# A feed-forward stage and an eight-block pipeline, joined into one program with overlapping chunks

## Chip, cores and metric

The kernel runs on one core of a Trainium2 chip. The metric is device time in microseconds of one execution, the median of several runs. All work is in float32 unless a tile is marked bf16. The engines are PE (TensorE, matmuls), DVE (VectorE), ACT (ScalarE), POOL (GpSimd) and SP (SyncE, which here only issues DMAs).

## What is computed

A residual stream of 4096 tokens of width 128 passes through four stages: attention over heads inside each token with a layer norm, a gated feed-forward (the part that is moved), eight linear-attention blocks, and a mixture of experts with a final norm. Cut to what the change touches:

```
# stage B, after the first attention and norm; weights are int32 / 127
gate, up = x @ wg.T, x @ wu.T                 # hidden 384
x = layernorm(silu(gate) * up @ wd.T + x)

# eight blocks
for i in range(8):
    Q = elu(x @ Wq[i] + bq[i]) + 1;  K = elu(x @ Wk[i] + bk[i]) + 1
    V = x @ Wv[i] + bv[i]
    KV = sum over the sequence of K * V;  Ks = sum over the sequence of K
    a = gelu((Q * KV / (Q * Ks + 1e-6)) @ Wo[i] + bo[i])
    x = ln(a + x) * s1[i] + t1[i]
    f = gelu(gelu(x @ W1[i] + b1[i]) @ W2[i] + b2[i])
    x = ln(f + x) * s2[i] + t2[i]

# then: x0 = output of stage B; x = layernorm(x0 + x); router, top 8 of 64 experts, shared expert, sum, norm
```

The sums over the sequence run over 512 tokens, which is one chunk, so that each chunk passes through the blocks by itself.

## The kernel before, in words

The stream lies transposed in SBUF as `k.xt`, 128 partitions by 4096 tokens, and is worked on in 8 chunks of 512 tokens (`NC`, `CH`). The program has three parts one behind another, each a `Block` with one hand-ordered instruction list per engine: `stage_a` (attention), `stage_b` (feed-forward) and `stage_cd` (blocks, routing, experts, sum). Between two parts all engines meet at a barrier, and the semaphores of the part that ended are cleared. Engines run in order, and a wait holds up all that is queued behind it on its engine.

`stage_b` is software-pipelined over steps s = 0 to 11. In step s, chunk s gets its projections: for each of three hidden tiles j a gate matmul (L497) and an up matmul (L500), each into two alternating banks (0/1 and 2/3), ACT applies silu (L526), DVE multiplies (L546). Chunk s-1 gets the down projection (L510, bank 4, three matmuls) and the residual sum (DVE, L554). Chunk s-2 is transposed forward (L426, bank 5) for the norm's statistics (DVE L433 to L438), POOL makes the reciprocal root (L444, L446), DVE normalises (L453). Chunk s-3 is transposed back (L462, bank 6) and ACT writes it to `k.xt` (L530), which is signalled by `x_ready`. Chunk s-4 is copied by POOL to `k.xt0` (L564), where it is kept for the sum after the blocks.

`stage_cd` is pipelined over 64 items, n = 8 * block + chunk, one step per item. The lags are: 0 query, key and value projections (L784 to L788, banks 0 to 2), with exp on ACT (L978, L981) and min, add and products on DVE (L1146 to L1220); 1 the normaliser 1/z as exp(-ln) on ACT (L986, L989), product with it on POOL (L1379), output projection (L859, bank 3), gelu on ACT (L1032), residual sum on POOL (L1404); 2 the first norm (L426 and L462 in banks 6 and 7, DVE L1204 to `k.xt`); 3 W1 (L754, four matmuls in banks 4 and 5) with gelu (L957); 4 W2 (L829, bank 3) with gelu (L1011) and the sum on POOL (L1396); 5 the second norm. Exp/Ln and gelu are in different ACT tables, so that each step has two table loads (L973 at its start, L991 before the gelus). A float32 matmul is two instructions of TensorE.

`stage_cd` and `stage_b` share the helpers `norm_fwd` (L426), `norm_stats` (L433 to L438), `norm_rstd` (L444, L446), `norm_apply` (L453) and `norm_back` (L462), and `load_block`, which SP uses to fetch one block's weights.

Of the kernel before, what the change touches and what calls it, by code (L numbers as in the profile page):

```python
# [5 lines left out]
F32 = mybir.dt.float32  # L6
# [7 lines left out]
P = 128  # L14
# [451 lines left out]
def stage_b(nc, k, a):  # L466


    with ExitStack() as ctx:
        sb = lambda n, s, t=F32: ctx.enter_context(nc.sbuf_tensor("b_" + n, s, t))  # L470
        sem = cleared_later(nc, ctx, "b_")
        w = sb("w", [P, 3 * HIDDEN])
        sg, h = sb("sg", [P, 2, CH]), sb("h", [P, 2, NJ, CH])
        w_done = sem("w_done")
        gate_done, up_done, silu_done, h_done, down_done = map(sem, "gate_done up_done silu_done h_done down_done".split())
        copied = sem("copied")
        ps = k.ps
        L = Norm(nc, ctx, sem, "b_ln", ps[5], ps[6], k.eps5)
        out_done = k.x_ready
        block = ctx.enter_context(nc.Block())  # L480
        DEPTH = 4
        at = lambda c: slice(c * CH, (c + 1) * CH)

        @block.sync
        def _(sp):
            load_block(sp, k, a, 0)

        @block.tensor
        def _(pe):
            pe.wait_ge(w_done, 1)  # L490
            for s in range(NC + DEPTH):
                if s < NC:
                    for j in range(NJ):
                        m = NJ * s + j
                        if m >= 2:
                            pe.wait_ge(silu_done, m - 1)
                        pe.matmul(ps[m % 2][:], w[:, j * P:(j + 1) * P], k.xt[:, at(s)], start=True, stop=True).then_inc(gate_done, 1)  # L497
                        if m >= 2:
                            pe.wait_ge(h_done, m - 1)
                        pe.matmul(ps[2 + m % 2][:], w[:, HIDDEN + j * P:HIDDEN + (j + 1) * P], k.xt[:, at(s)],  # L500
                                  start=True, stop=True).then_inc(up_done, 1)
                if 0 <= s - 2 < NC:
                    norm_fwd(pe, k, L, s - 2, s - 2)
                if 0 <= s - 1 < NC:
                    c = s - 1
                    if c >= 1:
                        pe.wait_ge(L.y_ready, c)
                    for j in range(NJ):
# [985 lines left out]
```

## Time and profile before

| | us |
|---|---|
| median of 3 runs (lowest to highest) | 1289.62 (1289.04 to 1290.75) |
| the profiled execution, its own time | 1290.79 |
| its span, first to last instruction | 1289.1 |

| engine | busy us | share of the span |
|---|---|---|
| PE | 1189.2 | 92% |
| DVE | 992.3 | 77% |
| ACT | 830.7 | 64% |
| POOL | 693.7 | 54% |

Stage A runs from the start to about 184 us of the span, stage B from 185 to 266.5, the block pipeline from 267.3 to about 1080, and routing, experts and the sum fill the rest. A share of busy time is a mean over these stages; the change touches the time from 185 to some 340 us alone. PEclk in a stretch is the granted clock of TensorE as a fraction of full speed, which is 1.00 at 2.4 GHz and 0.50 at 1.2 GHz.

### The profile page before, as it was taken

The page shows a single profiled execution, that of the slowest core. Times are in us where ns is not written, and L with a number is a line of the kernel's source. Part 1 is how long each engine was busy: PE and PEld are TensorE (multiplying, and loading weights), DVE is VectorE, ACT ScalarE, POOL GpSimd, SP SyncE. Part 2 cuts the span into 40 slices and gives each one's busy share as a digit, 9 for nine tenths or more (in the row PEclk, how much of TensorE's full clock was granted, in tenths as well). Part 3 has the DMA queues.
Part 4 walks back from the last instruction along what each step waited for, and adds up shares of the span by engine and source line. Part 5 has one row for each costly group of instructions (what it writes and reads, how often), then busy time and mean ns, then how long its engine had stood idle before and what let it go on. Part 6 is the DMA issues. An engine that isn't in the chain of part 4 may idle for free. (4 is left out here: it accounts for less than half of the span.)

```text
span 1289.1 us, 19319 instructions
## 1 busy us (share of the span) xinstructions
PE 1189.2 (92%) x5225; PEld 719.6 (56%) x5225; DVE 992.3 (77%) x3345; ACT 830.7 (64%) x1342; POOL 693.7 (54%) x848
## 2 busy tenths in 40 slices
PE   6999979958999999999999999999999997579867
PEld 5888854423545455545544555555455554458867
DVE  6999945646888888888888888888888877856446
ACT  2444432247778787887887887878878875535335
POOL 4887840224555545545455455454554576647775
PEclk9999989969999999999999999999999999769669
DMA  2000000040000200200200200200200020336553
GB/s 92 2 1 2 2 26 1 0 155 1 1 1 10 81 1 2 90 0 1 90 1 1 91 1 1 91 1 1 97 1 1 1 82 1 59 82 196 157 181 91
DMA packets 41881, 54.52 MB, mean 42 GB/s; under 512 B 13573, under 2 KB 31463, under 8 KB 41776
## 3 DMA queue, kind: packets, MB, share of 16 engines
q1 hardware_dynamic: 34608, 41.49, 10.0%
q0 software_dynamic: 7168, 11.81, 3.1%
q8 instruction: 44, 0.72, 0.2%
q14 instruction: 61, 0.50, 0.1%
HBM read 39.37 MB, written 24.66 MB: 50 GB/s over the span
## 5 line engine op out<-in xcount | busy, mean ns | idle before, releaser
L754 PE MATMUL bank<-xt,wf 128*128 128x512 f32 x512 | 241.0, 593 | 1.5 <-ACT c_second L957 1.5
L957 ACT ACTIVATE c_second<-bank,wf 128x512 f32<-128x512 f32 x256 | 175.6, 688 | 95.9 <-PE bank L754 82.6
L829 PE MATMUL bank<-c_second,wf 128*128 128x512 f32 x512 | 230.2, 592 | 0.0
L453 DVE TENSOR_SCALAR c_third<-bank,c_ln_mv,c_ln_rstd 128x128 f32<-128x128 f32 x512 | 174.6, 404 | 18.4 <-POOL c_ln_rstd L446 13.8
L433 DVE BATCH_NORM_STATS2 c_ln_st<-bank 128x6 f32<-128x128 f32 x512 | 114.0, 285 | 74.5 <-PE bank L426 74.5
L829 PEld LDWEIGHTS bank<-c_second,wf 128*128 128x128 f32 x512 | 97.0, 190 | 120.5 <-issue 120.5
L754 PEld LDWEIGHTS bank<-xt,wf 128*128 128x128 f32 x512 | 92.1, 190 | 94.0 <-issue 93.2
L446 POOL TENSOR_TENSOR c_ln_rstd<-c_ln_var,mhalf 128x4 f32<-128x4 f32 x128 | 132.4, 1034 | 10.0
L1379 POOL TENSOR_TENSOR c_first<-c_first 128x512 f32<-128x512 f32 x64 | 81.0, 1265 | 101.6 <-ACT c_first L989 101.6
L1396 POOL TENSOR_TENSOR c_third<-c_third,xt 128x512 f32<-128x512 f32 x64 | 81.9, 1280 | 75.3 <-ACT c_third L1011 75.3
L1404 POOL TENSOR_TENSOR c_third<-c_third,xt 128x512 f32<-128x512 f32 x64 | 81.4, 1271 | 64.5 <-ACT c_third L1032 64.5
L444 POOL TENSOR_TENSOR c_ln_var<-c_ln_mv,eps 128x4 f32<-128x4 f32 x128 | 27.3, 213 | 140.0 <-DVE c_ln_mv L438 140.0
L426 PEld LDWEIGHTS bank<-ident,c_third 128*128 128x128 f32 x512 | 58.8, 141 | 58.5 <-issue 45.3
L1167 DVE TENSOR_SCALAR c_first<-c_first 128x512 f32<-128x512 f32 x64 | 87.1, 1361 | 0.8 <-ACT c_first L981 0.8
L426 PE MATMUL bank<-ident,c_third 128*128 128x128 f32 x512 | 79.3, 278 | 8.2 <-POOL c_third L1404 5.1
L973 ACT ACT_TABLE_LOAD x65 | 83.4, 1283 | 2.6 <-PEq L157 1.5
L462 PEld LDWEIGHTS bank<-ident,c_third 128*128 128x128 f32 x512 | 62.0, 141 | 40.5 <-issue 36.6
L991 ACT ACT_TABLE_LOAD x65 | 83.4, 1283 | 1.1
L462 PE MATMUL bank<-ident,c_third 128*128 128x128 f32 x512 | 77.9, 275 | 6.5 <-DVE c_third L453 6.4
L784 PE MATMUL bank<-xt,wqkv 128*128 128x512 f32 x128 | 67.9, 613 | 3.3 <-PEq L157 2.3
L859 PE MATMUL bank<-c_first,c_wo_kv 128*128 128x512 f32 x128 | 66.5, 601 | 4.4 <-POOL c_first L1379 4.4
L216 PE MATMUL bank<-ident,a_prod 128*128 128x128 f32 x512 | 63.7, 279 | 7.3 <-issue 4.4
(223 smaller groups left out, 2523.9 us busy)
## 6 DMA issues: line engine op xcount, KB each, us to landing
contrib<-zeros SPq DMA_DIRECT2D x32, 512.0 KB, 5.0
c_first<-in_wgu SPq DMA_DIRECT2D x32, 192.0 KB
c_first<-in_wd SPq DMA_DIRECT2D x32, 96.0 KB
wf<-in_w SPq DMA_DIRECT2D x8, 258.0 KB, 2.9
wf<-in_w SPq DMA_DIRECT2D x8, 256.5 KB, 2.9
xt<-in_xt SPq DMA_DIRECT2D x8, 256.0 KB, 5.2
rows<-base SPq DMA_DIRECT2D x8, 256.0 KB, 4.4
out<-c_third SPq DMA_DIRECT2D x32, 64.0 KB, 1.6
```

The costliest lines, as they stand in the source:

```text
L426: mm = pe.transpose(L.fwd[:, j * D:(j + 1) * D], L.y[:, c % 2, j * D:(j + 1) * D], k.ident[:])
L433: st = dve.bn_stats(L.st[:, j, :], L.fwd[:, j * D:(j + 1) * D])
L446: pool.tensor_tensor(L.rstd[:, c % 2, :], L.var[:], k.mhalf[:], ALU.pow).then_inc(L.rstd_done, 1)
L453: ts = dve.tensor_scalar(L.xn[:, c % L.ring, j, :], L.fwd[:, j * D:(j + 1) * D], L.mv[:, j, 0:1], L.rstd[:, c % 2, j:j + 1], ALU.subtract, ...
L462: mm = pe.transpose(L.back[:, j * D:(j + 1) * D], L.xn[:, c % L.ring, j, :], k.ident[:])
L754: pe.matmul(b_h[j % 2][:], k.wf1[:, g % 2, j * P:(j + 1) * P], k.xt[:, at(c)], start=True, stop=True).then_inc(hp_done, 1)
L829: mm = pe.matmul(b_g[:], k.wf2[:, g % 2, j * D:(j + 1) * D], h[:, c % 2, j, :], start=j == 0, stop=j == NF - 1)
L957: act.activation(h[:, c % 2, j, :], b_h[j % 2][:], ACT.Gelu_apprx_tanh, bias=k.wf1[:, g % 2, FF + j:FF + j + 1]).then_inc(hg_done, 1)
L973: act.preload_act_table_set(EXP_LN_SET)
L991: act.preload_act_table_set(GELU_SET)
L1167: dve.tensor_scalar(ek[:], ek[:], 1.0, None, ALU.min).then_inc(ekmin_done, 1)
L1396: pool.tensor_tensor(L2.y[:, c % 2, :], g2[:], k.xt[:, at(c)], ALU.add).then_inc(L2.y_ready, 1)
```

## The change

`stage_b` goes. Its steps become steps -4 to 7 of the block pipeline (`stage_bcd`), with `HEAD = 4` and `chunk(s, lag) = s + 4 - lag`: four steps with feed-forward work alone, then four in which chunks 4 to 7 get their projections while chunks 0 to 3 go through the first block, then the tail of the feed-forward. The barrier between the two parts goes. The feed-forward now uses the block pipeline's banks: gate has bank 4 alone and up bank 5 alone (two each before), down shares bank 3 with Wo and W2, the transposes share banks 6 and 7 with both block norms, and there are waits that keep the users of a bank apart. Weights and scratch lie over tiles that the routing uses later (`side`, `fourth`, `fifth`, `sixth`).

```diff
-def stage_cd(nc, k, a):
+def stage_bcd(nc, k, a):
...
+        HEAD = 4
+        chunk = lambda s, lag: s + HEAD - lag if 0 <= s + HEAD - lag < NC else None
...
+        fw = side[:].rearrange("p c j w -> p (c j w)")[:, 0:3 * HIDDEN]
+        fh = fourth[:].rearrange("p (r j w) -> p r j w", r=2, j=NJ)
+        fs = pair(part(sixth, 0, 2))
+        B = Norm(nc, ctx, sem, "c_ffn", b_fwd, b_back, k.eps5, xn=quad(part(fifth, 2, 2)), y=pair(part(fifth, 0, 2)))
...
         def _(pe):
+            def gate_up(c, j):
+                m = NJ * c + j
+                if m >= 1:
+                    pe.wait_ge(fsilu_done, m)
+                pe.matmul(b_h[0][:], fw[:, j * P:(j + 1) * P], k.xt[:, at(c)], start=True, stop=True).then_inc(proj_done, 1)
+                if m >= 1:
+                    pe.wait_ge(fh_done, m)
+                pe.matmul(b_h[1][:], fw[:, HIDDEN + j * P:HIDDEN + (j + 1) * P], k.xt[:, at(c)], start=True, stop=True).then_inc(proj_done, 1)
...
-            for s in range(FROM + ROUTE):
+            pe.wait_ge(fw_done, 1)
+            for s in range(-HEAD, FROM + ROUTE):
...
-                    pe.wait_ge(x_ready, n + 1)
+                    if n < NC:
+                        pe.wait_ge(ffn_ready, n + 1)
+                    else:
+                        pe.wait_ge(x_ready, n + 1 - NC)
...
+                if (c := chunk(s, 2)) is not None:
+                    done(pe, L1.xn_done, s, A_N1)
+                    norm_fwd(pe, k, B, c, c)
+                if (c := chunk(s, 0)) is not None:
+                    gate_up(c, 0)
+                if (c := chunk(s, 1)) is not None:
+                    if c >= 1:
+                        pe.wait_ge(B.y_ready, c)
+                    done(pe, g1_done, s, A_WO + 1)
+                    for j in range(NJ):
+                        pe.wait_ge(fh_done, NJ * c + j + 1)
+                        mm = pe.matmul(b_g[:], fw[:, 2 * HIDDEN + j * P:2 * HIDDEN + (j + 1) * P], fh[:, c % 2, j, :], start=j == 0, stop=j == NJ - 1)
+                    mm.then_inc(down_done, 1)
+                if (c := chunk(s, 0)) is not None:
+                    gate_up(c, 1)
+                    gate_up(c, 2)
+                if (c := chunk(s, 3)) is not None:
+                    if c >= 1:
+                        pe.wait_ge(ffn_ready, c)
+                    done(pe, x1_done, s, A_N1 + 1)
+                    done(pe, x_ready, s, A_N2 + 1)
+                    norm_back(pe, k, B, c, c)
...
                 if i := item(s, A_W2):
...
                     done(pe, g1_done, s, A_WO + 1)
+                    if (c_ := chunk(s, 1)) is not None:
+                        pe.wait_ge(B.y_ready, c_ + 1)
...
                 if i := item(s, A_N2):
                     n, g, c = i
                     done(pe, L1.xn_done, s, A_N1)
+                    if (c_ := chunk(s, 2)) is not None:
+                        pe.wait_ge(B.xn_done, c_ + 1)
                     norm_fwd(pe, k, L2, n, c)
                 if i := item(s, A_N1):
...
+                    if (c_ := chunk(s, 3)) is not None:
+                        pe.wait_ge(ffn_ready, c_ + 1)
                     norm_back(pe, k, L1, n, c)
...
         def _(act):
...
+                if (c := chunk(s, 0)) is not None:
+                    if c == 0 or s >= 0:
+                        act.preload_act_table_set(SILU_SET)
+                    for j in range(NJ):
+                        m = NJ * c + j
+                        act.wait_ge(proj_done, 2 * m + 1)
+                        if m >= 2:
+                            act.wait_ge(fh_done, m - 1)
+                        act.activation(fs[:, m % 2, :], b_h[0][:], ACT.Silu).then_inc(fsilu_done, 1)
+                if (c := chunk(s, 3)) is not None:
+                    act.wait_ge(B.back_done, c + 1)
+                    act.activation(k.xt[:, at(c)], b_back[:], ACT.Copy).then_inc(ffn_ready, 1)
-                if s <= N:
+                if 0 <= s <= N:
                     act.preload_act_table_set(GELU_SET)
...
         def _(dve):
...
+                if (c := chunk(s, 2)) is not None:
+                    norm_stats(dve, k, B, c, c)
+                if (c := chunk(s, 0)) is not None:
+                    ffn_hidden(c, 0)
+                if (c := chunk(s, 2)) is not None:
+                    norm_apply(dve, k, B, c, c)
+                if (c := chunk(s, 1)) is not None:
+                    dve.wait_ge(down_done, c + 1)
+                    if c >= 2:
+                        dve.wait_ge(B.fwd_done, c - 1)
+                    dve.tensor_tensor(B.y[:, c % 2, :], b_g[:], k.xt[:, at(c)], ALU.add).then_inc(B.y_ready, 1)
+                if (c := chunk(s, 0)) is not None:
+                    ffn_hidden(c, 1)
+                    ffn_hidden(c, 2)
...
+                    if n < NC:
+                        dve.wait_ge(copied, n + 1)
...
         def _(pool):
...
+                if (c := chunk(s, 2)) is not None:
+                    norm_rstd(pool, k, B, c, c)
...
+                if (c := chunk(s, 4)) is not None:
+                    pool.wait_ge(ffn_ready, c + 1)
+                    pool.tensor_copy(k.xt0[:, at(c)], k.xt[:, at(c)]).then_inc(copied, 1)
```

Besides, `x_ready` counts the blocks alone, block 0's weights are issued by SP at the head of the joined part, and some semaphores are merged (the chain of small DVE instructions behind the routing counts on one semaphore, with a wait behind each).

What the change does to the order is seen on PE. Before, one full step of `stage_b` (L497 gate, L500 up, L510 down) was this:

```order
L497 MATMUL bank0<-xt,b_w 128x512
L500 MATMUL bank2<-xt,b_w 128x512
L497 MATMUL bank1<-xt,b_w 128x512
L500 MATMUL bank3<-xt,b_w 128x512
L497 MATMUL bank0<-xt,b_w 128x512
L500 MATMUL bank2<-xt,b_w 128x512
L426 MATMUL bank5<-ident,b_ln_y 128x128 x4
L510 MATMUL bank4<-b_h,b_w 128x512 x3
L462 MATMUL bank6<-ident,b_ln_xn 128x128 x4
```

and step 2 of the block pipeline, on PE, with the barrier between them, was this:

```order
L426 MATMUL bank6<-ident,c_third 128x128 x4
L784 MATMUL bank0<-xt,wqkv 128x512
L786 MATMUL bank1<-xt,wqkv 128x512
L788 MATMUL bank2<-xt,wqkv 128x512
L462 MATMUL bank7<-ident,c_third 128x128 x4
L859 MATMUL bank3<-c_first,c_wo_kv 128x512
```

Now step 2 holds both, with gate at L660, up at L663, down at L729, Wo at L818 and the projections at L713 to L717; `c_fifth` is the feed-forward norm's scratch, `c_third` the block norms':

```order
L717 MATMUL bank2<-xt,wqkv 128x512
L426 MATMUL bank6<-ident,c_fifth 128x128 x4
L660 MATMUL bank4<-xt,c_side 128x512
L663 MATMUL bank5<-xt,c_side 128x512
L729 MATMUL bank3<-c_fourth,c_side 128x512 x3
L660 MATMUL bank4<-xt,c_side 128x512
L663 MATMUL bank5<-xt,c_side 128x512
L660 MATMUL bank4<-xt,c_side 128x512
L663 MATMUL bank5<-xt,c_side 128x512
L462 MATMUL bank7<-ident,c_fifth 128x128 x4
L462 MATMUL bank7<-ident,c_third 128x128 x4
L818 MATMUL bank3<-c_first,c_wo_kv 128x512
```

The forward transpose of the feed-forward comes behind the projections of the block and ahead of all other feed-forward work, in the bank that the block norm's forward transpose has just filled; the output projection comes behind all of it.

On ACT, one step of the block pipeline (step 2) was, from its Exp/Ln table load (L973) on:

```order
L973 ACT_TABLE_LOAD
L978 ACTIVATE c_first<-bank0,wqkv 128x512
L981 ACTIVATE c_first<-bank1,wqkv 128x512
L986 ACTIVATE c_first<-c_first,eps6,c_ksum 128x512
L989 ACTIVATE c_first<-c_first 128x512
L991 ACT_TABLE_LOAD
L1032 ACTIVATE c_third<-bank3,wo 128x512
```

and is now, with silu at L957 and the copy of a finished feed-forward chunk at L960:

```order
L932 ACT_TABLE_LOAD
L937 ACTIVATE c_first<-bank0,wqkv 128x512
L940 ACTIVATE c_first<-bank1,wqkv 128x512
L945 ACTIVATE c_first<-c_first,eps6,c_ksum 128x512
L948 ACTIVATE c_first<-c_first 128x512
L951 ACT_TABLE_LOAD
L957 ACTIVATE c_sixth<-bank4 128x512 x3
L960 ACTIVATE xt<-bank7 128x512
L962 ACT_TABLE_LOAD
L1003 ACTIVATE c_third<-bank3,wo 128x512
```

A third table load (L951, silu) comes in ahead of three silus, and the gelu table's load (L962) stands behind the copy of the feed-forward chunk.

## Rows read from the trace of the kernel before

**Rows 1.** Busy time by stretch; columns: stretch, length, busy by engine, PEclk, DMA share, GB/s

```profile
185.00:267.00 82.00, 71.81 (x208) 34.71 (x208) 43.13 (x137) 20.40 (x33) 14.21 (x24) 0.94 0.04 10
...
267.30:283.70 16.40, 10.32 (x18) 4.10 (x18) 7.18 (x18) 11.15 (x12) 3.99 (x6) 0.71 0.84 305
...
400.00:1000.00 600.00, 598.68 (x1959) 302.96 (x1958) 506.39 (x1763) 487.09 (x636) 303.86 (x342) 1.00 0.08 30
```

**Rows 2.** Timeline, TensorE: first pass of a feed-forward chunk, last stage-B transpose, first projections

```profile
208.92 1.02 PE L497 MATMUL bank<-xt,b_w 128*128 128x512 f32 x2
...
217.52 1.02 PE L497 MATMUL bank<-xt,b_w 128*128 128x512 f32 x2
...
264.11 1.09 PE L462 MATMUL bank<-ident,b_ln_xn 128*128 128x128 f32 x4 [3.88 <-DVE b_ln_xn L453]
...
267.50 2.04 PE L784 MATMUL bank<-xt,wqkv 128*128 128x512 f32 x2 [2.31 <-PEq L157]
...
329.28 1.02 PE L784 MATMUL bank<-xt,wqkv 128*128 128x512 f32 x2
...
341.54 1.02 PE L784 MATMUL bank<-xt,wqkv 128*128 128x512 f32 x2
```

**Rows 3.** Timeline, one step of the block pipeline (start, length, engine, line, operands, idle before)

```profile
305.22 1.02 PE L784 MATMUL bank<-xt,wqkv 128*128 128x512 f32 x2
...
307.79 3.60 PE L829 MATMUL bank<-c_second,wf 128*128 128x512 f32 x8
...
311.23 0.60 PE L462 MATMUL bank<-ident,c_third 128*128 128x128 f32 x4
...
311.66 1.88 PE L754 MATMUL bank<-xt,wf 128*128 128x512 f32 x4
...
313.38 1.02 PE L859 MATMUL bank<-c_first,c_wo_kv 128*128 128x512 f32 x2
...
314.44 0.69 ACT L1032 ACTIVATE c_third<-bank,wo 128x512 f32<-128x512 f32 x1 [0.17 <-PE bank L859]
...
316.53 0.66 PE L426 MATMUL bank<-ident,c_third 128*128 128x128 f32 x4 [0.41 <-POOL c_third L1404]
```

**Rows 4.** Timeline, feed-forward: projection, silu, product

```profile
203.33 1.02 PE L500 MATMUL bank<-xt,b_w 128*128 128x512 f32 x2
...
203.53 0.60 ACT L526 ACTIVATE b_sg<-bank 128x512 f32<-128x512 f32 x1 [1.12 <-PE bank L497]
...
204.44 0.69 DVE L546 TENSOR_TENSOR b_h<-b_sg,bank 128x512 f32<-128x512 f32 x1 [1.03 <-PE bank L500]
```

**Rows 5.** Timeline, the normalisation behind a forward transpose

```profile
305.42 0.89 DVE L433 BATCH_NORM_STATS2 c_ln_st<-bank 128x6 f32<-128x128 f32 x4 [3.06 <-PE bank L426]
...
307.14 1.24 POOL L446 TENSOR_TENSOR c_ln_rstd<-c_ln_var,mhalf 128x4 f32<-128x4 f32 x1
...
308.41 1.37 DVE L453 TENSOR_SCALAR c_third<-bank,c_ln_mv,c_ln_rstd 128x128 f32<-128x128 f32 x4 [0.45 <-POOL c_ln_rstd L446]
```

**Rows 6.** Timeline, ScalarE at the end of the first block step

```profile
272.00 1.28 ACT L991 ACT_TABLE_LOAD   x1
...
273.29 1.28 ACT L973 ACT_TABLE_LOAD   x1
...
274.58 0.69 ACT L978 ACTIVATE c_first<-bank,wqkv 128x512 f32<-128x512 f32 x1
```

**Rows 7.** Line 1167 (minimum over the keys): ns shortest/median/longest

```profile
L1167 DVE TENSOR_SCALAR c_first<-c_first x64: 418/1451/1457, 272.0 to 1033.8; 128x512 f32<-128x512 f32 x64
```

**Rows 8.** A pause of TensorE, and stretches of 3 us: length, PE busy, PEclk

```profile
278.79 2.04 PE L859 MATMUL bank<-c_first,c_wo_kv 128*128 128x512 f32 x2 [2.73 <-POOL c_first L1379]
...
277.00:280.00 3.00, 1.22 (x2) 0.71 1.05 420
...
292.00:295.00 3.00, 0.88 (x6) 1.00 0.00 0
...
295.00:298.00 3.00, 3.00 (x5) 0.56 0.02 5
```

More of the change, by code:

```diff
@@ L650, in stage_cd @@
         v, fl, lo = sb("v", [P, 2, TPC, E]), sb("fl", [P, 2, TPC, E], BF16), sb("lo", [P, TPC, E], BF16)
-        hot_hi, hot_lo = sb("hot_hi", [P, 3, TPC, E * 8], BF16), sb("hot_lo", [P, 2, TPC, E * 8], BF16)
-        pay = sb("pay", [P, 2, TPC, NG * P], BF16)
+        fourth, fifth, sixth = sb("fourth", [P, 6 * CH]), sb("fifth", [P, 4 * CH]), sb("sixth", [P, 4 * CH])
+        hot_hi = fourth[:].bitcast(BF16).rearrange("p (r j w) -> p r j w", r=3, j=TPC)
+        hot_lo = fifth[:].bitcast(BF16).rearrange("p (r j w) -> p r j w", r=2, j=TPC)
+        pay = sixth[:].bitcast(BF16).rearrange("p (r j w) -> p r j w", r=2, j=TPC)
         low = sb("low", [P, NT])
@@ L751, in w1_half @@
                     for j in (first, first + 1):
+                        if n == 0 and j == 0:
+                            pe.wait_ge(fh_done, NC * NJ)
                         if n >= 1 or j >= 2:
@@ L774, in _ @@
                     n, g, c = i
-                    done(pe, L2.xn_done, s, A_N2 + 1)
+                    if item(s, A_N2 + 1):
+                        pe.wait_ge(L2.xn_done, s - A_N2)
+                    elif (c_ := chunk(s, 3)) is not None:
+                        pe.wait_ge(B.xn_done, c_ + 1)
                     norm_fwd(pe, k, L1, n, c)
@@ L858, in _ @@
                     done(pe, g2_done, s, A_W2)
+                    if (c_ := chunk(s, 1)) is not None:
+                        pe.wait_ge(B.y_ready, c_ + 1)
                     pe.matmul(b_g[:], wo_kv[:, c % 2, :], qz[:, c % 2, :], start=True, stop=True).then_inc(wo_done, 1)
@@ L897, in _ @@
                 shared(c, part)
[L898 to L899 removed]
+            pe.wait_ge(prep, DIAG)
+            pe.wait_ge(made_done, 12)
             dg = diag[:].rearrange("p (g b m q) -> p g b m q", b=8, m=HALF // 2, q=2)
@@ L968, in pay_half @@
                     act.activation(pay[:, c % 2, j, :], hot_lo[:, c % 2, j, :], ACT.Copy, scale=scale[:, t:t + 1]).then_inc(pay_p, 1)
-            for s in range(FROM + ROUTE):
+            for s in range(-HEAD, FROM + ROUTE):
                 r = s - FROM
-                if s <= N:
+                if 0 <= s <= N:
                     act.preload_act_table_set(EXP_LN_SET)
@@ L1259, in _ @@
             dve.wait_ge(fold_mm, 1)
-            dve.tensor_copy(tab[:], d_fold[:, 0:PAIRS]).then_inc(tabc_done, 1)
-            dve.wait_ge(tabc_done, 1)
+            dve.tensor_copy(tab[:], d_fold[:, 0:PAIRS]).then_inc(prep, 1)
+            dve.wait_ge(prep, TAB)
             chain(dve.tensor_scalar(tok1[:], tab[:].bitcast(I32), 2.0 ** -16, -float((127 + 7) * TILE), ALU.mult, ALU.add))
-            dve.tensor_scalar(token[:], tok1[:], 0.0, None, ALU.max).then_inc(token_done, 1)
+            chain(dve.tensor_scalar(token[:], tok1[:], 0.0, None, ALU.max))
             chain(dve.tensor_scalar(none[:], tok1[:], 0.0, None, ALU.is_lt))
@@ L1269, in _ @@
             chain(dve.tensor_scalar(row_f[:], valid[:], -float(TOKENS), float(TOKENS), ALU.mult, ALU.add))
-            dve.tensor_tensor(k.sum_row[:], row_f[:], k.token_of[:], ALU.add).then_inc(sumrow_done, 1)
+            chain(dve.tensor_tensor(k.sum_row[:], row_f[:], k.token_of[:], ALU.add))
             dve.wait_ge(x_out, 16 * NC)
-            dve.wait_ge(reduce_done, 6)
+            dve.wait_ge(const_done, 14)
             def shared_hidden(c):
```

225 lines of the change are left out of this document (73 added, 152 removed).

## Prediction

> **What bounds the kernel now.** Read first the busy time by stretch, then the timeline of TensorE at the joint of the two parts. In the steady blocks TensorE is busy 598.68 of 600 us at full clock; in stage B it is busy 71.81 of 82.00 us; in the first 16.40 us of the blocks 10.32, with a PEclk of 0.71 [rows 1]. So the kernel is bound by TensorE nearly everywhere, and the joint is a hole: the last chunk's normalisation and the first chunk's walk through the block have nothing beside them. Between the last transposes of stage B (264.11) and the first projections (267.50) lie barrier and copy; from there to the start of step 6 (329.28) pass 61.8 us for six steps, and the next one, which is steady, takes 12.26 [rows 2].
>
> **The most that can be had.** A full feed-forward step takes 8.60 us (208.92 to 217.52) [rows 2]. In a block step the three projections take 2.57 (305.22 to 307.79), W2 3.44, a set of four transposes 0.43 (311.23 to 311.66), and one matmul, which is two instructions, 0.86 [rows 3]; W1 is four of them (3.43), Wo one. Up to the start of step 7 TensorE has 8 x 8.60 = 68.8 of feed-forward, 7 x 2.57 + 6 x 0.86 + 4 x 3.43 + 3 x 3.44 + 15 x 0.43 = 53.6 of block work, together 122.4. It takes from 185 to 341.54, that is 156.5. So 34 us are waits or half clock, some 3 of them at the very start, which stays. If the joined steps ran at TensorE's own work, the change would give 31 us.
>
> **What the joined steps wait for.** TensorE's list is in order, so each step is walked along it. I place the handoffs by rows: silu begins 0.20 after the gate's slot and takes 0.60; the product begins 0.25 after the up slot (up starts 203.33, its slot ends 204.19, product 204.44) and takes 0.69 [rows 4]. From the end of a forward transpose to the normalised chunk it is 0.2 + 4.36 (305.42 to 309.78) [rows 5]. From the end of Wo's slot through gelu and POOL's sum to the next forward transpose it is 2.29 (314.24 to 316.53) [rows 3]. A table load is 1.28 [rows 6].
>
> Head (steps -4 to -1): the work of the first four stage-B steps, which ended at 217.52 [rows 2]. Gate and up now have one bank each. A next up must wait for the product (0.25 + 0.69 against 0.86 for the gate between them, plus a restart of some 0.1), about 0.2 at six places: 1.2. Then the first projection waits for ACT's copy: 0.2 + 0.60 and a restart, 1.0. It starts at 219.7.
>
> Step 0: work 2.57 + 8.60, single bank 0.2, copy 0.9: 12.3.
> Step 1: two table loads back to back (gelu, exp: 2.57, as in [rows 6]) put the exps and all of DVE behind them late, by which the last up waits 1.0; work 12.0. After Wo, gelu waits for the table load that stands behind the copy, and the path to the next forward transpose is 3.3 instead of 2.3. With the transposes: 16.9.
> Step 2: the feed-forward's forward transposes stand right behind the projections and share a bank with the block norm, so they wait 4.56 after it, with 2.57 of cover: pause 2.0. Work 12.9, copy 0.9 (the block's back transposes wait for the shared bank), Wo to transposes 2.3, bank and restart 0.3: 18.4.
> Step 3: the same with W1, which covers most of the last path: work 16.3, pauses 2.0 + 0.9 + 0.2 + 0.5: 20.0.
> Step 4: pause 2.0; then W2 must wait in the shared bank for the last feed-forward sum. That sum stands on DVE behind norm 6: the minimum of line 1167 meets POOL's product and ends about 5.6 after the step's start, then 0.75, statistics 1.4, POOL 1.4, apply 1.37, sum 0.69, done at 11.3. TensorE was ready at 8.0: pause 3.3. Work 14.6, last path 0.6: 20.5, and 20.6 with a restart.
> Step 5: 2.0, then the second norm's transposes wait for chunk 7 to leave the bank, 1.6, and a last 0.2; work 12.9: 16.7. Step 6: a steady step and one set of transposes, 12.7.
>
> The minimum of line 1167 takes 418 ns alone and 1451 in the median, next to POOL's product [rows 7]. I let it end with the product in steps 4 and 5, 0.8 us later each, with W2 and the transposes behind it. The Trainium skill (SBUF — State Buffer, Who interferes with whom) says that DVE in a two-port mode and POOL never share their port, and the later one waits the whole instruction out. By that rule the two 0.8 stand; without it step 4 and step 5 would be 1.6 shorter together.
>
> Sum: 12.3 + 16.9 + 18.4 + 20.0 + 20.6 + 16.7 + 12.7 = 117.6, from 219.7 to 337.3. Before, step 7 started at 341.54: **4.2 us gained** if the clock stays full.
>
> **The clock.** After a pause of 2.73 a pair of matmul instructions took 2.04 us instead of 1.02, and a stretch of 3 us with 0.88 busy was followed by one with PEclk 0.56 [rows 3, 8]. So pauses of 2.0 to 3.3 us can bring TensorE to half clock (1.2 GHz); the trace of before has none of them inside work like this, so bound it from both sides. Below: no fall, 0. Above: each of the pauses in steps 2 to 5 is followed by a stretch at half clock, costing 1 us where the next pause takes up part of it (projections 5.1 instead of 2.6) and 3.4 for W2 in step 4 (6.9 instead of 3.4), 8 in all. I take 3.5: the two pauses of 3.3 us fall, as the one of 2.73 did, and cost 0.9 and 2.6.
>
> All else I cost at nothing. SP's issue of block 0's weights stands ahead of the zero fills, under four feed-forward steps. POOL's copies to `xt0` end before its next reciprocal root is due; if not, a norm is 0.6 late. The longer chain of small DVE instructions behind the routing adds about one wait of 0.1. Steady steps, routing, experts and sum issue the same work.
>
> Result: -4.2 + 3.5 = -0.7. The profiled execution took 1290.79 itself (span 1289.1), 1.2 above the median of 1289.62; the sum is a difference, so it holds against the median: 1288.9, said as **1289.0, no change that can be told** (0.2%, or 2.6 us, is about what a measurement of this kernel tells from no change).
>
> **Rivals.**
> - *The clock holds and some waits are shorter.* The gain is 3 to 10 us, middle 1284. For it: the head and step 0 are dense, and the stretch with 0.88 busy of 3 was itself still at full clock [rows 8]. Against: a wait of 2.73 did bring the clock down. Chance 0.29.
> - *TensorE packs its work.* My walk leaves some 27 us of waits (337.3 - 185 - 122.4, less 3 at the start). If half of them or less remain, 15 to 27 us are gained, 1263 to 1275. For it: 34 us of holes are there to fill. Against: it needs the block's chain to run beside feed-forward work, and the list puts the feed-forward transposes behind the block norm, and Wo behind the feed-forward. Chance 0.08.
> - *Slower by the clock.* Mechanism: pauses in steps 2 to 5 keep TensorE at half clock in the dense work behind them. At 1.0, 1.2, 1.5 and 3.4 us plus one in step 5 the sum is 8, that is 1293.4; if stretches run on into the feed-forward matmuls, each further 3 us at half cost 1.5, up to 1298. It decides from the point where the clock costs 6.8 (4.2 + 2.6), that is three falls with W2 among them. The Trainium skill (TensorE: Matmul & The Clock Gate, HAM oscillation) describes this: pauses between bursts throttle the engine again and again, and each burst starts cold. Before, the joint had four such spells anyhow, two of which go. Chance 0.28.
> - *The forecast*, within 2.6 us: 0.35.
>
> **Numbers.** Faster 0.37 (0.29 + 0.08), same 0.35, slower 0.28. The range leaves out the packing case and the ends of the others: from 1280 (a fifth of the 27 us less, with the clock full: 4.2 + 5.4) to 1297 (the clock at its upper bound and walked waits longer by as much as a seventh). The forecast's own range is 1287 to 1292.2.
>
> **What would show it.** In the changed profile: the block's first projection near 219.7 and step 7's near 341, step by step 12, 17, 18, 20, 21 to 24, 17, 13; pauses of TensorE ahead of the feed-forward's forward transposes (2.0, released by DVE's norm), ahead of the block's forward transposes in steps 1 and 2 (3.3 and 2.3, released by POOL), and ahead of the first W2 (3.3, released by the feed-forward sum); three table loads a step on ACT. PEclk between 250 and 320 tells the cases apart: 1.00 is the first rival, 0.7 to 0.85 the third. I am wrong in the walk if the steps are 14 or shorter, and wrong in the clock if steps are as walked and the total is not.

## The result, and the profile after

The changed kernel took **1288.06 us** in the median (1285.89 to 1289.83), the kernel before, run beside it, 1290.52 (1286.19 to 1294.13). The ratio is **0.9982, with a 95% interval of 0.9975 to 0.9989**: 2.3 us less, inside the 0.2% that was called no change, and 0.9 us under the forecast of 1289.0. That nearness is in part luck: the forecast was 0.7 us below the kernel before, the measured difference is 2.5 us in the medians, and the kernel before itself came 0.9 higher this time (1290.52 instead of 1289.62). The profiled execution took 1287.91 itself, with a span of 1286.2.

The page of the changed kernel: span, then busy time, share and instructions of each engine.

```profile
span 1286.2 us, 19315 instructions
...
PE 1190.0 (93%) x5225; PEld 719.1 (56%) x5225; DVE 993.4 (77%) x3345; ACT 836.1 (65%) x1346; POOL 695.0 (54%) x848
```

The joint of the changed kernel by stretch, cut where the feed-forward starts and where the first projections of block steps 0, 2, 4, 5 and 7 start. Columns as in [rows 1]: stretch, length, busy of PE, PEld, DVE, ACT, POOL, then PEclk, DMA share, GB/s.

```profile
184.00:217.70 33.70, 32.94 (x78) 13.61 (x79) 15.46 (x42) 8.23 (x15) 3.54 (x7) 0.95 0.48 172
217.70:247.00 29.30, 25.14 (x70) 11.50 (x71) 17.30 (x51) 18.31 (x22) 6.04 (x8) 0.97 0.00 1
247.00:286.70 39.70, 34.93 (x94) 15.61 (x93) 24.26 (x80) 20.90 (x28) 11.32 (x14) 0.90 0.00 0
286.70:307.20 20.50, 15.31 (x49) 7.16 (x48) 10.78 (x37) 10.02 (x14) 6.98 (x8) 1.00 0.00 1
307.20:336.50 29.30, 26.13 (x94) 13.36 (x93) 23.16 (x85) 20.38 (x28) 14.96 (x18) 1.00 0.00 1
...
400.00:1000.00 600.00, 598.67 (x1957) 302.80 (x1956) 506.63 (x1767) 486.59 (x637) 305.19 (x343) 1.00 0.08 30
```

The head is dense, 32.94 of 33.70 us. The joined steps are not: 4.2, 4.8, 5.2 and 3.2 us idle in the four stretches behind it. The clock is below full for a while in the first two of these and at 1.00 in the last two. The steady blocks are what they were, 598.67 of 600 against 598.68.

The timeline of TensorE in the changed kernel: the first projection of the block's steps 0 to 5 and 7, and instructions that end its longest pauses. Columns: start, length, operation, in brackets the idle time before it and what ended it.

```profile
217.71 1.10 PE L713 MATMUL bank<-xt,wqkv 128*128 128x512 f32 x2 [0.78 <-ACT xt L960]
230.06 1.13 PE L713 MATMUL bank<-xt,wqkv 128*128 128x512 f32 x2 [0.69 <-ACT xt L960]
...
246.18 1.09 PE L426 MATMUL bank<-ident,c_third 128*128 128x128 f32 x4 [3.26 <-POOL c_third L1403]
247.06 1.92 PE L713 MATMUL bank<-xt,wqkv 128*128 128x512 f32 x2
...
265.42 0.98 PE L426 MATMUL bank<-ident,c_third 128*128 128x128 f32 x4 [2.17 <-issue]
266.20 1.91 PE L713 MATMUL bank<-xt,wqkv 128*128 128x512 f32 x2
...
286.71 1.02 PE L713 MATMUL bank<-xt,wqkv 128*128 128x512 f32 x2
...
291.31 0.66 PE L426 MATMUL bank<-ident,c_fifth 128*128 128x128 f32 x4 [1.86 <-DVE c_third L453]
...
297.86 3.67 PE L782 MATMUL bank<-c_second,wf 128*128 128x512 f32 x8 [2.88 <-DVE c_fifth L1164]
...
307.17 1.02 PE L713 MATMUL bank<-xt,wqkv 128*128 128x512 f32 x2
...
336.55 1.02 PE L713 MATMUL bank<-xt,wqkv 128*128 128x512 f32 x2
```

These rows stand where [rows 2] stood before. Step 0 starts at 217.71 instead of 267.50, step 7 at 336.55 instead of 341.54, so 50 us of earlier start have shrunk to 5. Both are to be measured from the first matmul of the feed-forward, which itself started at 184.00 instead of 186.08. That part of the 5 us is older than anything that the change touched: in stage A, the same code, the first score transposes (L236) came at 12.64 instead of 14.23. **From the first gate matmul to step 7 it is 152.55 us instead of 155.46: 2.9 us.** Behind step 7 as much was lost (949.65 us to the end instead of 947.56) as the early start had brought, so the whole span is shorter by the same 2.9 (1286.2 against 1289.1). That the two cancel is chance. In a second profile of the changed kernel (told of below) neither happened: first gate matmul at 186.09, 152.72 to step 7, 947.59 from there to the end.

The long pauses stand where they were foretold. After Wo of step 1 TensorE waits 3.26 for POOL's sum; after Wo of step 2 it waits 2.17, for which the profile names no releaser ("issue"), but POOL's sum ends at 265.3, 0.1 ahead; in step 4 the feed-forward's forward transposes wait 1.86 for the block norm (DVE, L453), with which they share a bank; and the first W2 waits 2.88 for the feed-forward sum (L1164).

### The profile page after: what moved, and what is told of

Same layout as the page of the kernel before. It is cut to its first block and busy times, and to the rows that moved or that the text cites. A ratio compares the mean times of both kernels' runs of the same rounds, so it can differ in the third digit from the quotient of the medians.

```text
span 1286.2 us, 19315 instructions
## 1 busy us (share of the span) xinstructions
PE 1190.0 (93%) x5225; PEld 719.1 (56%) x5225; DVE 993.4 (77%) x3345; ACT 836.1 (65%) x1346; POOL 695.0 (54%) x848
## 5 line engine op out<-in xcount | busy, mean ns | idle before, releaser
L453 DVE TENSOR_SCALAR c_third<-bank,c_ln_mv,c_ln_rstd 128x128 f32<-128x128 f32 x512 | 174.6, 403 | 18.4 <-POOL c_ln_rstd L446 17.4
L1403 POOL TENSOR_TENSOR c_third<-c_third,xt 128x512 f32<-128x512 f32 x64 | 81.3, 1271 | 83.0 <-ACT c_third L1003 83.0
L462 PEld LDWEIGHTS bank<-ident,c_third 128*128 128x128 f32 x512 | 62.0, 142 | 39.1 <-issue 35.7
L982 ACT ACTIVATE c_third<-bank,wf 128x512 f32<-128x512 f32 x64 | 44.0, 688 | 42.2 <-PE bank L782 42.2
L713 PE MATMUL bank<-xt,wqkv 128*128 128x512 f32 x128 | 67.5, 610 | 1.5 <-ACT xt L960 1.5
L216 PE MATMUL bank<-ident,a_prod 128*128 128x128 f32 x512 | 61.9, 274 | 7.2 <-issue 4.3
```

Source lines behind the costliest of these rows:

```text
L453: ts = dve.tensor_scalar(L.xn[:, c % L.ring, j, :], L.fwd[:, j * D:(j + 1) * D], L.mv[:, j, 0:1], L.rstd[:, c % 2, j:j + 1], ALU.subtract, ...
L462: mm = pe.transpose(L.back[:, j * D:(j + 1) * D], L.xn[:, c % L.ring, j, :], k.ident[:])
```

## The experiments

The expectations set four theories of the changed kernel against each other. *List theory*, the forecast's: waits that follow from the order of TensorE's list make the joined steps long. *ScalarE theory*: its three table loads and the gelus do. *Barrier theory*: the overlap gives nothing, and all that is gained is the border between the two parts (barrier and clearing). *Clock theory*: pauses cost through the half clock behind them. All numbers "to step 7" are from the first gate matmul to the first projection of step 7, of one profiled execution each; ratios are of medians of repeated runs against the kernel before on the same chip, with 95% intervals.

**No overlap, twice.** The same program, but the block starts when all 8 chunks are through the whole feed-forward (8 steps of projections and 4 for the rest).

```
-        HEAD = 4
+        HEAD = 12
```

> HEAD is 12 in place of 4: the joined program, but all feed-forward steps ahead of the first block step. Nothing overlaps; the barrier is gone and gate and up have one bank each. List theory (the joined steps are paced by waits in TensorE's list, and the overlap itself gives some 3 us): the single banks cost 2.3 us over 8 chunks (1.3 measured over 4), the missing barrier gives 1.4 back, so 1 us slower than before and 3 us slower than the changed kernel. Barrier theory (the gain is the barrier's going, the overlap gives nothing): within 1 us of the changed kernel, 2 us faster than before.

Measured: 1288.04 us, ratio 0.9965 (0.9951 to 0.9978); 154.49 to step 7, that is 1.0 less than before. The median says 4.5 us less, the profile 1.0 (its execution, 1290.33, was the slowest of seven), so both kernels were run again side by side:

> The changed kernel as it is, as the measure for the next three on the same chip: 1288, 2 to 3 us under the kernel before. In the profile, from the first gate matmul to the first projection of step 7 between 152 and 156 us; the steps that a fall of the clock touches (2, 3 and 4) may differ from the first profile by 0.5 to 3 us each, the others by 0.1.

> HEAD is 12, as before. By the profiles, from the first gate matmul to step 7 it takes 154.5 us against 152.6 of the changed kernel and 155.5 of the kernel before, so it should be 1 us faster than before and 2 us slower than the changed kernel. By the medians of its first runs it was 0.35% faster than before, so 2 us faster than the changed kernel: then half clock or something outside of the joint counts, or the first runs lay low by chance.

Measured: changed 1288.12, ratio 0.9983 (0.9972 to 0.9995), 152.72 to step 7; without overlap 1287.98, ratio 0.9979 (0.9969 to 0.9989), 151.72 to step 7. **With and without the overlap the time is the same**, to within the some 2 us that the two intervals leave. The 2 us by which the profiles had expected the kernel without overlap to be slower did not come, nor did the 3 us of the list theory's first expectation. The timeline of TensorE without overlap, second run (first gate matmul, last transposes of the feed-forward, first projection):

```profile
185.69 2.08 PE L660 MATMUL bank<-xt,c_side 128*128 128x512 f32 x2 [2.19 <-DVE c_side L1105]
...
264.21 1.09 PE L462 MATMUL bank<-ident,c_fifth 128*128 128x128 f32 x4 [3.88 <-DVE c_fifth L453]
265.09 1.91 PE L713 MATMUL bank<-xt,wqkv 128*128 128x512 f32 x2
```

and its busy time from there to step 7:

```profile
265.00:337.40 72.40, 61.58 (x172) 28.41 (x171) 48.25 (x158) 53.94 (x68) 28.89 (x30) 0.91 0.00 1
```

From the last transposes to the first projection it is 0.88 us instead of the 3.39 of [rows 2]. So leaving out the border gives 2.5 us. The feed-forward up to its last transposes takes 0.5 more (78.52, before 78.03), with its single banks and its new order together; what the single banks cost alone is seen further down. The rest of the difference to before, 1.7, lies in the seven steps (72.32 instead of 74.04), where less of the time is at half clock: PEclk is 0.91, before it is 0.88 (267.3 to 341.5). In the first run without overlap the border gave 2.5 as well, but the feed-forward took 79.55 (its first matmuls stay at half clock for longer, the second and third with 1.91 us each instead of 1.57 and 1.02) and the seven steps 74.06 at 0.88. So the 2.5 of the border stand in both runs, and what half clock takes changes from execution to execution.

**Less overlap.** `HEAD = 6`: six of the eight chunks have had their projections when the block starts.

> HEAD is 6: only chunks 6 and 7 are projected beside block steps. List theory: two more steps alone at 8.85 us, then steps 0 to 6 at 12.4, 17.0, 14.9, 12.1, 12.2, 12.3, 12.3 in place of 12.4, 17.0, 19.1, 20.5, 20.5, 16.7, 12.7; first block projection near 235.4, step 7 about 8 us earlier than in the changed kernel; total about 1280. A theory in which overlap pays for each chunk expects it slower than the changed kernel by 1 to 2 us, since less is overlapped. Barrier theory: the same as the changed kernel.

Measured: 1279.93, ratio 0.9909 (0.9893 to 0.9926), 143.19 to step 7: head 50.6, then 11.43, 17.84, 14.34, 12.20, 12.24, 12.26, 12.27. The timeline of TensorE:

```profile
265.16 1.08 PE L426 MATMUL bank<-ident,c_third 128*128 128x128 f32 x4 [3.26 <-POOL c_third L1403]
266.03 1.91 PE L713 MATMUL bank<-xt,wqkv 128*128 128x512 f32 x2
...
279.90 0.63 PE L426 MATMUL bank<-ident,c_third 128*128 128x128 f32 x4 [2.17 <-issue]
280.37 1.02 PE L713 MATMUL bank<-xt,wqkv 128*128 128x512 f32 x2
...
292.11 0.63 PE L426 MATMUL bank<-ident,c_third 128*128 128x128 f32 x4 [0.46 <-issue]
```

Only steps 0 and 1 still hold feed-forward projections, and step 2 the last down projection; when the block's W1 (step 3) and W2 (step 4) come, they are past. The pauses of 3.26 and 2.17 stand as in the changed kernel, but from step 3 on a step takes 12.2 to 12.3, as long as a steady one. The list theory had said about 1280. This speaks against the barrier theory (no difference) and against the view that each chunk more beside the blocks pays: with half as much of it the overlap is worth 8 us. It does not part list from ScalarE, since with six chunks ahead steps 2 and 3 lose their silu table load too; the next two runs do.

**Transposes and sum later.** In every step, those of the head too, TensorE's forward transposes of the feed-forward go behind the down projection; DVE does the sum, which W2 waits for, ahead of the feed-forward's statistics.

```
 (TensorE)
-                if (c := chunk(s, 2)) is not None:
-                    done(pe, L1.xn_done, s, A_N1)
-                    norm_fwd(pe, k, B, c, c)
                 if (c := chunk(s, 0)) is not None:
                     gate_up(c, 0)
...
                     mm.then_inc(down_done, 1)
+                if (c := chunk(s, 2)) is not None:
+                    done(pe, L1.xn_done, s, A_N1)
+                    norm_fwd(pe, k, B, c, c)
 (VectorE)
   before:  norm_stats, ffn_hidden 0, norm_apply, sum, ffn_hidden 1, ffn_hidden 2
   now:     ffn_hidden 0, sum, norm_stats, ffn_hidden 1, norm_apply, ffn_hidden 2
```

> On TensorE the feed-forward's forward transposes stand behind the down projection in place of ahead of the gate; on DVE the residual sum stands ahead of the norm's statistics and the normalisation between the second and third product. List theory: the pause of 2.0 us behind the projections in steps 2 and 3 is covered (2 us each), in step 4 that one and two thirds of the 2.9 before W2 go (4.3), 7 to 9 us in all, about 1280. ScalarE theory (three table loads and the gelus pace the joined steps): 2 us or less. Clock theory (pauses cost through half clock): above 8, with PEclk 1.00 from 250 on.

Measured: 1281.53, ratio 0.9914 (0.9890 to 0.9938), 146.73 to step 7: head 35.7, then 12.35, 16.87, 17.83, 18.14, 16.43, 16.68, 12.70. The timeline of TensorE at the first W2:

```profile
293.56 2.81 PE L782 MATMUL bank<-c_second,wf 128*128 128x512 f32 x6 [0.92 <-DVE c_fifth L1160]
```

W2's pause is 0.92 instead of 2.88, the pause of 1.86 ahead of the transposes is gone, and step 4 is 4.0 shorter. The seven steps are 7.8 shorter together, as the list theory had said (7 to 9), with every table load in its place: the ScalarE theory had allowed 2 at most. The total came 1.5 us above the 1280 expected, because the head, which was not thought of, takes 2.0 us more. There the transposes had stood between one chunk's last up matmul and the next chunk's first gate; now those follow each other through the single banks, and an up matmul waits for a product that stands on DVE behind the normalisation:

```profile
212.23 1.12 PE L663 MATMUL bank<-xt,c_side 128*128 128x512 f32 x2 [0.46 <-DVE c_fourth L1102]
```

**Gelu's table first.** ScalarE loads gelu's table ahead of the feed-forward copy and not in step 0.

```
+                if 1 <= s <= N:
+                    act.preload_act_table_set(GELU_SET)
                 if (c := chunk(s, 3)) is not None:
                     act.wait_ge(B.back_done, c + 1)
                     act.activation(k.xt[:, at(c)], b_back[:], ACT.Copy).then_inc(ffn_ready, 1)
-                if 0 <= s <= N:
-                    act.preload_act_table_set(GELU_SET)
```

> ACT loads the gelu table ahead of the copy of the feed-forward chunk, and not in step 0, where no gelu follows. List theory: step 1 gives 1.0 (exps earlier) and 1.3 (gelu behind Wo no longer waits for the load), steps 2 and 3 lose 0.3 each: 1.7 us in all, about 1286.4. ScalarE theory: each of the four loads was on the path, 4 us or more.

Measured: 1288.21, ratio 0.9975 (0.9963 to 0.9987), 152.87 to step 7: neither the 1.7 us of the list theory nor 4. Step 1 fell from 17.00 to 15.56, by 1.4 instead of the 2.3 expected. The changed kernel shows what it removed, in the timeline of ScalarE:

```profile
242.10 0.60 ACT L960 ACTIVATE xt<-bank 128x512 f32<-128x512 f32 x1 [1.16 <-PE bank L462]
242.72 1.28 ACT L962 ACT_TABLE_LOAD   x1
244.01 0.69 ACT L1003 ACTIVATE c_third<-bank,wo 128x512 f32<-128x512 f32 x1
244.72 1.28 ACT L932 ACT_TABLE_LOAD   x1
```

Step 4, however, grew to 22.05. The timeline of TensorE with gelu's table first:

```profile
298.60 5.26 PE L782 MATMUL bank<-c_second,wf 128*128 128x512 f32 x8 [2.88 <-DVE c_fifth L1164]
```

After the same pause of 2.88 us the same eight instructions took 5.26 us, not 3.67, with PEclk 0.70 between 298.6 and 303.9. So the table load costs 1.4 in one step, and in this profile 1.6 came back through the clock. Without that it would have been some 1.3 in all, by the profiles; the medians show no gain. The theory that ScalarE's loads make the joined steps long has fallen.

**Two banks each in the head.** Gate and up alternate between their own banks and those of the first two block projections, until the block needs those.

```
+        gate_bank = lambda m: b_q if m < NJ * HEAD and m % 2 else b_h[0]
+        up_bank = lambda m: b_k if m < NJ * HEAD and m % 2 else b_h[1]
...
-                    pe.wait_ge(fsilu_done, m)
+                    pe.wait_ge(fsilu_done, m - 1 if two else m)
...
+                    if n == 0:
+                        pe.wait_ge(fsilu_done, NJ * HEAD)
...
```

> In the head steps, where the banks of the block's q and k projections are free, gate and up alternate between two banks again. List theory: the 1.2 us that four head steps lose to single banks come back: first block projection 1.2 us earlier after the first gate matmul (32.5 instead of 33.7), all else equal, total 1286.8. If single banks cost nothing, no change.

Measured: 1285.62, ratio 0.9961 (0.9947 to 0.9974), 151.55 to step 7. The head takes 32.15, 1.6 less (1.2 expected), so single banks cost 1.6 us in four head steps; step 4 took 22.16, again with the clock fallen behind the pause ahead of W2, whose eight instructions took 5.37 us.

**Pauses filled.** Matmuls whose result nobody reads stand in three pauses: 3 and 2 ahead of the block's forward transposes in steps 2 and 3, 3 ahead of the first W2. No other work changes.

```
+            def filler(m):
+                for _ in range(m):
+                    pe.matmul(b_h[0][:], k.ident[:], fw[:, 0:CH], start=True, stop=True)
...
+                if s in (2, 3):
+                    pe.wait_ge(fsilu_done, NJ * (s + HEAD))
+                    filler(5 - s)
...
+                if s == 4:
+                    pe.wait_ge(hg_done, NF)
+                    filler(3)
```

> The changed kernel with matmuls that nobody reads in three pauses of TensorE: three ahead of the block norm's forward transposes of step 2 (2.6 us in a pause of 3.3), two in step 3 (1.7 in 2.2), three ahead of the first W2 (2.6 in 2.9), into bank 4, which is free there. Clock theory: the granted clock stays 1.00 from 190 us on, and steps 1 to 4, which took 17.0, 19.1, 20.5, 20.5 us (and 22.1 for the last in two profiles where the clock fell ahead of W2), take 16.9, 18.4, 20.0, 20.4: about 1.3 us from first gate to step 7. If the clock still falls, it is not these pauses; if it stays and the steps keep their length, half clock costs nothing here and the walk was short by 1.3.

Measured: 1288.44, ratio 0.9973 (0.9961 to 0.9984), 151.09 to step 7: head 33.7, then 12.35, 16.58, 18.45, 20.16, 20.46, 16.70, 12.70. TensorE alone, by stretch and in the timeline at steps 2 and 4:

```profile
185.00:341.00 156.00, 141.97 (x409) 0.99 0.10 36
```

```profile
242.60 2.74 PE L658 MATMUL bank<-c_side,ident 128*128 128x512 f32 x6
...
246.02 0.63 PE L426 MATMUL bank<-ident,c_third 128*128 128x128 f32 x4 [0.69 <-POOL c_third L1413]
246.48 1.02 PE L720 MATMUL bank<-xt,wqkv 128*128 128x512 f32 x2
...
296.24 3.67 PE L792 MATMUL bank<-c_second,wf 128*128 128x512 f32 x8 [0.30 <-DVE c_fifth L1174]
```

With the pauses filled the clock stayed full (the 0.99 holds the start of the feed-forward; from 217 to 335 it is 1.00), and the steps add up to 117.40, 1.3 being expected. So in the profile of the changed kernel the clock costs 118.84 - 117.40 = 1.4 us in the seven steps, and what is left over TensorE's own work is waits, which stay when TensorE is kept busy. This rests on profiles: the medians (0.9973 here, 0.9982 and 0.9983 for the changed kernel) cannot tell 1.4 us.

**All edits together, with `HEAD` at 6, 7 and 8.** Two banks, gelu's table first and the later transposes (these only where the block runs beside, so that the head does not pay).

> HEAD 6, two banks in the head steps, the later transposes and earlier sum from step 0 on, gelu table ahead of the copy. List theory, against the HEAD 6 run (143.2 us from first gate to step 7): two banks 2, step 2 11 in place of 14.3, step 1 1.4 less: 136.5, total near 1273.5, 1.3% under the kernel before. If the joined steps are paced by something else, the parts don't add up: 1278 or more.

> All four edits with HEAD 7. List theory: one more step alone costs 8.6, step 1 loses its projections (16.2 to about 13), steps 2 and 3 one lag each (about 1 apiece): 3 us more than at HEAD 6, total 1277. If overlap of the projections were not worth its waits anywhere, HEAD 7 would be the faster one.

> All four edits with HEAD 8: only the last chunks' down projection and norms lie beside block steps 0 to 2. List theory: against HEAD 7 one more step alone, 8.6, and step 0 without projections (11.4 to about 9 or 10, since the keys' product waits on DVE behind the feed-forward norm) and step 1 to 12: 3 to 5 us more than HEAD 7, total 1281. Against the run without any overlap (1288) it shows what the tail alone is worth: 5 to 8 us.

Measured with 6: **1273.85, ratio 0.9879 (0.9864 to 0.9893)**; with 7: 1277.47, ratio 0.9892 (0.9869 to 0.9915); with 8: 1280.20, ratio 0.9900 (0.9883 to 0.9916), where 1273.5, 1277 and 1281 were expected. To step 7 they take 139.44, 141.66 and 147.59 (the last in the slowest of its four executions, 1283.33). The best of them, by stretch (head, then seven steps) and in TensorE's timeline:

```profile
185.00:233.70 48.70, 48.38 (x131) 22.91 (x132) 26.08 (x76) 12.61 (x21) 7.39 (x13) 0.97 0.33 119
233.70:324.80 91.10, 81.64 (x251) 39.01 (x250) 66.09 (x221) 61.76 (x80) 36.60 (x43) 0.96 0.00 1
```

```profile
260.79 0.63 PE L426 MATMUL bank<-ident,c_third 128*128 128x128 f32 x4 [2.30 <-POOL c_third L1418]
...
272.20 0.66 PE L426 MATMUL bank<-ident,c_third 128*128 128x128 f32 x4 [2.56 <-DVE c_fifth L453]
...
273.56 1.91 PE L722 MATMUL bank<-xt,wqkv 128*128 128x512 f32 x2
```

It is 1.2% under the kernel before and 1.1% under the changed one. TensorE is still idle 9.5 us of the 91.1. The two longest pauses are those of 2.30 and 2.56; the second is followed by projections at half clock (1.91 instead of 1.02), the first is not. The total hit its forecast, but the joint did not: 136.5 was expected for it. The 2.9 us that are missing stand in step 3, which takes 15.30 instead of the 12.20 of the plain HEAD 6. The feed-forward's normalisation, moved back by the later transposes, now stands on DVE right ahead of the block's work, and the statistics of the block norm start 1.4 us behind their transposes (274.12 behind 272.69) instead of 0.2. Half of the loss is that, the other half is half clock on TensorE from there on (PEclk 0.57 from 280 to 284).

## Why the prediction was right

**The head.** Forecast 219.7 from a start at 186.1, that is 33.6; measured 33.71. Behind the last transposes' slot the first projection waited 0.95 for the copy (L960), where 1.0 was given. (The idle times in the profile's brackets, here 0.78, are counted from the modelled end of the matmul before, which lies 0.16 to 0.17 behind the end of its slot; the walk counted from slots.) The single banks cost somewhat more than was given: two banks each took 1.6 out, the 1.2 of the walk and 0.4 more.

**The walk of the seven steps.** This is the part on which all else stood:

| step | walked | changed | pauses filled |
|---|---|---|---|
| 0 | 12.3 | 12.35 | 12.35 |
| 1 | 16.9 | 17.00 | 16.58 |
| 2 | 18.4 | 19.14 | 18.45 |
| 3 | 20.0 | 20.51 | 20.16 |
| 4 | 20.6 | 20.46 | 20.46 |
| 5 | 16.7 | 16.68 | 16.70 |
| 6 | 12.7 | 12.70 | 12.70 |
| sum | 117.6 | 118.84 | 117.40 |

With the pauses filled no step but step 1 is off by more than 0.2, and steps 2 and 3 of the changed kernel are over the walk by 0.7 and 0.5, the two in which its PEclk fell. Step 1 was walked 0.3 too long: its last up matmul waited some 0.45, not 1.0. The named pauses came, counted from slots as the walk did: 3.3 forecast and 3.4 measured behind step 1's Wo, 2.3 and 2.3 behind step 2's (there the profile names no releaser, but POOL's sum, L1403, ends 0.1 ahead of the transposes), 2.0 and 2.0 ahead of the transposes in steps 4 and 5. W2's pause was 3.3 forecast and 3.05 measured (2.88 in brackets); step 4 came out right (20.6 against 20.46). The small deviations partly cancel, so the 0.2 us by which the sum is off is better than the single steps deserve.

**The minimum over the keys.** I let it end with POOL's product, 0.8 late, in steps 4 and 5. In step 4 the timeline of the changed kernel shows them side by side:

```profile
290.75 1.27 POOL L1376 TENSOR_TENSOR c_first<-c_first 128x512 f32<-128x512 f32 x1 [0.90 <-ACT c_first L948]
...
291.17 1.13 DVE L1148 TENSOR_SCALAR c_first<-c_first 128x512 f32<-128x512 f32 x1
```

It starts 0.42 behind the product's start, ends 0.28 after its end, and takes 1.13 instead of the 0.42 that it takes alone [rows 7]: 0.7 late. The Trainium skill (SBUF — State Buffer, Who interferes with whom) has the later of the two wait the other out; these rows agree to 0.14 us (292.02 for the product's end and 0.42 behind it would be 292.44, the minimum ended at 292.30), and steps 4 and 5 came at 20.46 and 16.68 as walked with the wait, not 0.8 shorter each.

**The clock: the term that was mis-sized.** I took 3.5 (bounds 0 and 8), from falls behind "the two pauses of 3.3 us", 0.9 for the one in step 1 and 2.6 for W2. It cost 1.4. The pause of 3.26 in step 1 did bring the clock down. Against the profile with filled pauses this cost 0.4 in the last transposes of step 1 and 0.4 in step 2. The pause of 2.17 in step 2, for which nothing was taken, brought it down as well: 0.3 in step 2 and 0.35 in step 3. Both are small because most of what half clock takes comes out of the next pause, as the upper bound had reckoned. In step 2 the three projections took 5.0 us instead of 2.6, but the feed-forward's transposes behind them, which wait 1.80 with the pauses filled, then did not wait at all. The large term, 2.6 for W2, did not come in the changed kernel: eight instructions took 3.67 at full clock, in both of its profiles. It did come, at 1.6 and 1.7, in two neighbours (gelu's table first, two banks). PEclk between 250 and 320, which was to tell the cases apart, was 0.96 in both profiles, nearer to the 1.00 of the first rival than to the 0.7 to 0.85 of the third. The difference of the two joints was thus -2.9 and not -0.7 (the 4.2 of the walk and 0.15 more gained in head and steps, less the 1.4), which the range of 1280 to 1297 covers. So the walk was right and the clock was priced 2.1 us too high. With 1.4 the sum would have been -2.8, at the very edge of the 2.6 that were called no change.

**The rivals.** *Packing* is false. The prediction counted its 27 us of waits from 185 and took off 3 for the very start, of which 1.1 lie ahead of the first gate matmul. From that matmul on it is 152.6 less the 122.4 of TensorE's own work, 1.6 for the first two pairs at half clock (184.00 to 187.31) and the 1.4 above: 27 us of waits are there, all of them, where half was the condition. *Slower by the clock* needed 6.8 us of half clock, of which there were 1.4. Its sum held an error: three falls with W2 among them give at most 3.4 + 1.5 + 1.2 = 6.1 by its own prices, so it needed four. *The clock holds* was nearest: 1.4 instead of 3.5, but the waits were as walked and not shorter, so only the 2.1 us of its clock came; with them the joint gained 2.9, just short of its 3 to 10.

The clock of the changed kernel fell twice in the seven steps, behind the pauses of 3.26 and 2.17, and not behind those of 1.86, 2.88 and 1.87. The Trainium skill (TensorE: Matmul & The Clock Gate, HAM oscillation) speaks of a throttle that comes again with each pause between bursts; this trace agrees for two of the five.

**What the prediction did not separate.** It counted the whole joint and so came out right, but it gave the reader no reason for the small gain but a race of pauses against holes. The runs tell it. The block alone after the feed-forward needs 78.5 + 0.9 + 72.3 = 151.7 to step 7, the changed kernel 152.6 and 152.7: starting the block some 50 us earlier gives nothing. What it takes out of the pipeline's own ramp it puts back as pauses in steps 1 to 5, because in them a feed-forward instruction waits in TensorE's list behind a block chain (norm, shared bank), or a block one (Wo, W2's bank) behind the feed-forward. The later transposes show it for steps 2 to 4, where moving two instructions in the lists took out 1.3, 2.4 and 4.0 us; for steps 1 and 5 it is read from the releasers. The gain over before is the border's, 2.5 us of 3.39: measured for the program without overlap, and carried over to the changed kernel because the two take the same time. With half the overlap the block's steps 3 to 6 are as long as steady ones, and 8 us under the changed kernel appear; with the three other edits as well, 14.

**What stays open.** Why the clock fell behind the pause ahead of W2 in two executions and not in two others, with the same 2.88 before it; the edits of the two neighbours are no cause that is shown, since an execution is profiled once. The median of the first run without overlap also lay lower against before (0.35%) than its profile explains; the second, 0.21% or 2.7 us, lies 1.0 from its profile's 3.7, within the interval.

## What to carry to other kernels

Overlapping two stages on an engine that runs its list in order is worth only the idle time that the new list can reach. Walk the list step by step with measured handoffs: where one stage's instruction stands behind the other's chain or in its bank, a new pause comes for an old one. Here seven walked steps were right to 0.3 us each at full clock and to 1.2 us of 118.8 in the changed kernel. Then try the amount of overlap before anything else (here a head of 4, 6 or 12 steps, and 6, 7 or 8 with the other edits): it was worth 8 us, more than any single reordering (6.5).

When parts are joined, measure separately what the vanished border gives, by a run that joins them without overlap; here that was the whole gain.

## What the runs showed of the hardware that was not expected

A pause of 2.88 us ahead of the same eight matmul instructions was followed by full clock in both profiles of the changed kernel (3.67 us) and by part of them at half clock in two others (5.26 and 5.37 us); with three matmuls in the pause it was at full clock. The pause of 2.17 behind step 2's Wo varies likewise: half clock in both profiles of the changed kernel (projections of 1.91), full clock with HEAD 6, with two banks and with the later transposes (1.02). The pause of 3.26 was followed by half clock in all five profiles that have it. So a single profile of this kernel does not tell what a pause of 2.2 to 2.9 us costs.

With the same code in stage A the feed-forward began anywhere from 183.86 to 186.15 us. The two profiles that began near 184 (the changed kernel's first, and the filled pauses) have the kernel's first sixteen transposes (L216) in 1.97 us; in that of the kernel before, of the changed kernel's second run, of HEAD 6, of two banks and of the second without overlap they take 3.68. So profiles of such kernels can differ by 2 us before the first changed instruction: compare stretches from a common instruction, not from the start.
